# Context units in another order: the next unit's rows and rotary keys under the softmax, weighted sums in other banks

### Which function is being tuned?

```python
kv_c = kv @ W_kvc                      # latent rows, 256 wide
q_c = q @ W_dq
k_nope = (kv_c @ W_uk).reshape(b, lk, H, HD)
v = (kv_c @ W_uv).reshape(b, lk, H, HD)
k_rope = _rope(kv_c @ W_kr, lk)
scores = (einsum('bhqd,bkhd->bhqk', q_nope, k_nope) + einsum('bhqr,bkr->bhqk', q_rope, k_rope)) * scale
good = (k_ids <= qs) & (k_ids >= qs - LOOKBACK)      # LOOKBACK = 8
attn = softmax(where(good, scores, NEG))
out = einsum('bhqk,bkhd->bqhd', attn, v).reshape(b, lq, H * HD) @ W_o
```

### What was edited?

On TensorE the next unit's transposes and key product move ahead of the turn of this unit's probabilities, with the 16 latent steps cut 5, 7 and 4 instead of 6 and 10; the weighted sums go to the banks in which the gathered rows are turned (TURN) and no longer to the banks of the scores (SC). On VectorE the next unit's splits and the turn of its keys move ahead of the low part of this unit's probabilities; the split of the keys follows it. ScalarE takes the turned rows ahead of rounding the probabilities. GpSimd prepares the next unit's mask and queries ahead of the gather.

```diff
--- before.py
+++ after.py
@@ -417,11 +417,11 @@
                         g.tensor_copy(hi, src).then_inc(s.q_hi, 1)
 
                 def step(u, b, k, latents, gathers, follows):
-                    if gathers:
-                        gather(u + 2, b + 1, (k + 2) % SLOTS)
                     if follows:
                         hold(g, s.sc_read, u * 2 + 2, s.spare)
                         prepare(u + 1, b + k % 2, k + 1)
+                    if gathers:
+                        gather(u + 2, b + 1, (k + 2) % SLOTS)
 
                 g.wait_ge(s.idx_ready, 1)
                 prepare(0, 0, 0)
@@ -472,6 +472,9 @@
                     v.wait_ge(s.kr_free, u + 2)
                     v.tensor_tensor(kr[0:R], rp[:, 0], rp[:, 1], ALU.add)
                     v.tensor_tensor(kr[R:P], rp[:, 0], rp[:, 1], ALU.add).then_inc(s.kr_raw, 1)
+
+                def split_keys(u):
+
                     v.wait_ge(s.kr_hi, u + 1)
                     v.tensor_tensor(k2[:, 1], kr[:], k2[:, 0], ALU.subtract).then_inc(s.kr_lo, 1)
 
@@ -499,21 +502,25 @@
                     v.tensor_tensor(sc[:], sc[:], rs[:].unsqueeze(2).broadcast_to([P, UG, WIN]), ALU.mult).then_inc(s.prob_ready, 1)
 
                 def step(u, b, k, latents, gathers, follows):
-                    turn_keys(u)
                     v.wait_ge(s.gap_ready, u + 1)
                     v.scalar_tensor_tensor(mask[:], gap[:], 0.0, diag[:], ALU.min, ALU.add).then_inc(s.mask_ready, 1)
                     v.wait_ge(s.kg_hi, u + 1)
                     v.tensor_tensor(kg[1][:], kvg[k][:, :, 0:KVC], kg[0][:], ALU.subtract).then_inc(s.kg_lo, 1)
                     softmax(u)
+                    if follows:
+                        split_turned(u + 1)
+                        split_queries(u + 1, b + k % 2, k + 1)
+                        turn_keys(u + 1)
                     v.wait_ge(s.pT_hi, u + 1)
                     v.tensor_tensor(pT[1][:].rearrange("j g r -> j (g r)"), ps[PT][0:WIN, :],
                                     pT[0][:].rearrange("j g r -> j (g r)"), ALU.subtract).then_inc(s.pT_lo, 1)
                     if follows:
-                        split_turned(u + 1)
-                        split_queries(u + 1, b + k % 2, k + 1)
+                        split_keys(u + 1)
 
                 split_queries(0, 0, 0)
                 split_turned(0)
+                turn_keys(0)
+                split_keys(0)
                 each_step(v, step)
 
             @block.scalar
@@ -545,22 +552,27 @@
                     act.wait_ge(sem, count)
                     act.activation(kg[0][:], kvg[k % SLOTS][:, :, 0:KVC], ACT.Copy).then_inc(s.kg_hi, 1)
 
-                def step(u, b, k, latents, gathers, follows):
+                def round_keys(u):
+
                     act.wait_ge(s.kr_raw, u + 1)
                     act.activation(k2[:, 0], kr[:], ACT.Copy).then_inc(s.kr_hi, 1)
+
+                def step(u, b, k, latents, gathers, follows):
                     act.wait_ge(s.shifted, u + 1)
                     act.activation(sc[:], sc[:], ACT.Exp).then_inc(s.exp_done, 1)
+                    if follows:
+                        take_turned(u + 1)
                     act.wait_ge(s.turned, u + 1)
                     act.activation(pT[0][:].rearrange("j g r -> j (g r)"), ps[PT][0:WIN, :], ACT.Copy).then_inc(s.pT_hi, 1)
                     if follows:
-                        take_turned(u + 1)
+                        round_keys(u + 1)
                     if latents:
                         take_latents(u + 4, k % 2)
                     at_i = slice(k % 2 * UG * GQ, (k % 2 + 1) * UG * GQ)
                     for c in range(CC):
                         act.wait_ge(s.out_done, u * CC + c + 1)
                         act.activation(qa[:, c, at(b), :, at_i].rearrange("p b h (g q) -> p (b h) g q", q=GQ),
-                                       ps[SC[c]][:].rearrange("p (g h q) -> p h g q", g=UG, q=GQ), ACT.Copy).then_inc(s.out_taken, 1)
+                                       ps[TURN[c]][:].rearrange("p (g h q) -> p h g q", g=UG, q=GQ), ACT.Copy).then_inc(s.out_taken, 1)
                     if follows:
                         take_gathered(u + 1, k + 1)
 
@@ -569,6 +581,7 @@
                     take_latents(w, w % 2)
                 take_turned(0)
                 take_gathered(0, 0)
+                round_keys(0)
                 each_step(act, step)
 
             @block.tensor
@@ -613,7 +626,6 @@
 
                     pe.wait_ge(s.q_lo, u * (CC + 1) + CC + 1)
                     pe.wait_ge(s.kr_lo, u + 1)
-                    pe.wait_ge(s.out_taken, u * 2 + 2)
                     for m in range(UG):
                         out = ps[SC[m // 2]][:, m % 2 * 2 * WIN:(m % 2 + 1) * 2 * WIN].rearrange("p (s j) -> p s j", s=2)
                         rows = slice(m * P, (m + 1) * P)
@@ -640,27 +652,31 @@
                     for c in range(CC):
                         for m in range(UG):
                             for a, z in ((0, 0), (0, 1), (1, 0)):
-                                mm = pe.matmul(ps[SC[c]][:, m * P:(m + 1) * P], kg[a][:, m, c * P:(c + 1) * P], pT[z][:, m, :],
+                                mm = pe.matmul(ps[TURN[c]][:, m * P:(m + 1) * P], kg[a][:, m, c * P:(c + 1) * P], pT[z][:, m, :],
                                                start=(a == 0 and z == 0), stop=(a == 1))
                         mm.then_inc(s.out_done, 1)
 
                 def step(u, b, k, more, gathers, follows):
-                    keys(u)
-                    if more:
-                        latents(u + 4, k % 2, range(0, 6))
                     scores(u)
                     if more:
-                        latents(u + 4, k % 2, range(6, 2 * KC))
+                        latents(u + 4, k % 2, range(0, 5))
+                    if follows:
+                        pe.wait_ge(s.out_taken, u * 2 + 2)
+                        turn_gathered(u + 1, k + 1)
+                    if more:
+                        latents(u + 4, k % 2, range(5, 12))
+                    if follows:
+                        keys(u + 1)
                     turn_probabilities(u)
-                    if follows:
-                        pe.wait_ge(s.tab_taken, u * 2 + 2)
-                        turn_gathered(u + 1, k + 1)
+                    if more:
+                        latents(u + 4, k % 2, range(12, 2 * KC))
                     weighted(u)
 
                 for w in range(SLOTS):
                     latents(w, w % 2, range(0, 2 * KC))
                 turn_gathered(0, 0)
                 pe.wait_ge(s.wkr_lo, 1)
+                keys(0)
                 each_step(pe, step)
```

### What did one profiled run look like?

The page is one execution under the profiler, slowest core; times in us unless marked ns, Lnnn a source line. Parts: engine busy times, 40 slices in busy tenths (PEclk is TensorE's granted clock), DMA queues, the critical chain, the costliest instruction groups (busy, mean ns, idle before and its releaser), DMA issues. The chain is left out here.

```text
span 3788.7 us, 58581 instructions
## 1 busy us (share of the span) xinstructions
PE 3476.4 (92%) x18620; PEld 2879.8 (76%) x18620; DVE 2218.1 (59%) x3524; ACT 1634.6 (43%) x2828; POOL 715.8 (19%) x832
## 2 busy tenths in 40 slices
PE   7899697999788999997869999999999999999987
PEld 6788666788756555554458888888889999999886
DVE  4366432446532444541267766777777777777777
ACT  3233222323221123222146665556555666666665
POOL 0144100034300112111113331111111111221211
PEclk9998598999778999988979999999999999999999
DMA  3433032343124200004347777777778788888887
GB/s 98 146 106 106 14 120 100 108 136 119 42 90 163 89 17 22 11 11 157 116 153 222 227 219 222 236 236 238 242 244 252 248 262 259 259 268 277 273 300 252
DMA packets 225809, 631.00 MB, mean 167 GB/s; under 512 B 25328, under 2 KB 76944, under 8 KB 225712
## 3 DMA queue, kind: packets, MB, share of 16 engines
q1 hardware_dynamic: 188192, 510.58, 39.6%
q0 software_dynamic: 35408, 115.00, 12.4%
q10 hardware_dynamic: 2112, 4.19, 0.3%
HBM read 558.33 MB, written 71.45 MB: 166 GB/s over the span
## 5 line engine op out<-in xcount | busy, mean ns | idle before, releaser
L1769 PE MATMUL bank<-e_xT,e_gu_hi 128*128 128x512 f32 (+8 forms) x3696 | 767.4, 349 | 15.3 <-DVE e_xT L1655 7.6
L1769 PEld LDWEIGHTS bank<-e_xT,e_gu_hi 128*128 128x128 f32 x3696 | 612.9, 189 | 64.0 <-issue 13.0
L1648 DVE TENSOR_TENSOR e_gu_lo<-raw,e_gu_hi 128x1024 fp32r<-128x1024 f32 x468 | 563.3, 1224 | 115.8 <-ACT e_gu_hi L1706 111.1
L1706 ACT ACTIVATE e_gu_hi<-raw 128x1024 fp32r<-128x1024 f32 x468 | 485.2, 1052 | 118.0 <-DMA raw<-in_e_w 81.2
L1771 PEld LDWEIGHTS bank<-e_xT,e_gu_lo 128*128 128x128 f32 x3696 | 480.5, 191 | 14.5
L1771 PE MATMUL bank<-e_xT,e_gu_lo 128*128 128x256 f32 (+8 forms) x3696 | 485.7, 274 | 0.0
L1648 DVE TENSOR_TENSOR e_dn_lo<-raw,e_dn_hi 128x1024 fp32r<-128x1024 f32 x252 | 308.8, 1225 | 91.8 <-ACT e_dn_hi L1706 85.9
L1784 PE MATMUL bank<-e_dn_hi,e_hT 128*128 128x512 f32 x780 | 317.1, 407 | 6.7 <-POOL e_wcol L1613 6.7
L1786 PE MATMUL bank<-e_dn_hi,e_hT 128*128 128x512 f32 x780 | 308.9, 396 | 0.0
L1785 PE MATMUL bank<-e_dn_lo,e_hT 128*128 128x512 f32 x780 | 308.7, 396 | 0.0
L1706 ACT ACTIVATE e_dn_hi<-raw 128x1024 fp32r<-128x1024 f32 x252 | 265.1, 1052 | 29.1 <-DMA raw<-in_e_w 29.0
(11 more groups left out here) (317 smaller groups left out, 6057.9 us busy)
## 6 DMA issues: line engine op xcount, KB each, us to landing
raw<-in_e_w SPq DMA_DIRECT2D x720, 512.0 KB, 5.0
c_cT<-in_ctxT SPq DMA_DIRECT2D x32, 1024.0 KB, 5.8
q_hw<-in_head_w SPq DMA_DIRECT2D x32, 512.0 KB, 3.6
m_raw<-in_wo SPq DMA_DIRECT2D x64, 256.0 KB, 2.6
tmp_kvr<-c_row SPq DMA_DIRECT2D x32, 384.0 KB, 4.2
q_x<-in_x SPq DMA_DIRECT2D x8, 512.0 KB, 3.7
m_wv<-in_head_v SPq DMA_DIRECT2D x32, 128.0 KB, 2.0
m_x<-in_x SPq DMA_DIRECT2D x2, 2048.0 KB, 8.3
```

The lines of the kernel that those rows point to most:

```text
L1648: v.tensor_tensor(w_at(j)[1][:], raw_at(j)[:], w_at(j)[0][:], ALU.subtract).then_inc(s.w_lo, 1)
L1706: act.activation(w_at(j)[0][:], raw_at(j)[:], ACT.Copy).then_inc(s.w_hi, 1)
L1769: pe.matmul(out[:, :, 0:n], w[0][:, k, :], xT[:, k, :, 0:n], start=(k == 0), stop=False)
```

### How long did it take before?

| what | before |
|---|---|
| time, median of 3 | 3793.38 us (3793.32 to 3803.92) |
| profiled execution | 3790.36 us, span 3788.7 us |
| TensorE busy over the span | 3476.4 us, 92% |
| VectorE, ScalarE, GpSimd busy | 59%, 43%, 19% |
| mean granted TensorE clock | 0.936 |
| latent products (line 585), busy | 260.3 us in 1024 matmuls |
| steady stretch of a context stage (187.6 to 270 us): TensorE busy, clock | 76.65 of 82.40 us, 0.92 |
| end of a context stage (386 to 435 us): TensorE busy, clock | 34.37 of 49.00 us, 0.56 |

### What was predicted before the run?

TensorE was taken to bound the units with latents. Shorter waits (12 us), a better clock (12 us) and the tail (12 us) made 3793 - 36 = 3757 us, range 3730 to 3788.

### What happened to the run time?

The edit cost 0.65% of the run time.

| | before | after |
|---|---|---|
| time, median | 3793.38 us | 3821.97 us (3808.37 to 3833.25) |
| ratio | 1 | 1.0065, 95% interval 1.0035 to 1.0095 |
| span of the profiled execution | 3788.7 us | 3831.6 us |
| TensorE busy, 18620 matmuls in both | 3476.4 us | 3537.4 us |
| TensorE idle (span less busy) | 312.3 us | 294.2 us |

The kernel became slower by 0.65%, about 29 us. The profiled execution of after is the slowest of its five (3833.25 us), so its trace shows more of the loss than the median does.

A forecast was written before the change was run, and what follows sets the result against it.

The forecast's parts named there:

- What bounds the stage: Context stages, twelve units per half with latent products: TensorE bounds them, 76.65 of 82.4 us busy, at granted clock 0.92.
- The longer waits that were counted there: TensorE in the context stages: 10.2 us in 4 waits for the softmax, 4.4 us in 4 ahead of the scores.
- That only 0.2 of 0.7 us of the wait would stay: Wait ahead of the weighted sums for low probabilities: 0.2 of 0.7 us stays, giving back about 12 us over 24 units.
- The clock's term: TensorE in units with latents: with idle gaps mostly gone, the clock gives back half a microsecond per unit, 12 us.
- The way to slower that was named: Weighted sums beside next scores: clock falls to 0.56, 24 units pay up to 2 us each, near 3810 us; slower, chance 0.08.
- The end of each half: Last units, without latents: 2.8 us of key turning leave the chain, net 2 us for each of six units, 12 us.
- GpSimd's later gathers: GpSimd in the context stages: gathers start later but are needed a unit later still; no time was counted for them.

### Why was the prediction wrong?

The kernel was forecast at 3757 us, 36 us faster; it took 3822 us, 29 us slower.

**Main cause of the outcome.** The change puts the scores of a unit right behind the weighted sums of the unit before, some 5.5 us of short products (72 to 144 columns), and it leaves a gap of 0.61 us ahead of them, because VectorE turns the next unit's keys (1.9 us) before it gives the low part of the probabilities, for which the weighted sums wait. With the two together TensorE's clock spends far more of the time at its lower level (1.2 instead of 2.4 GHz): the mean granted clock in the stretch from 200 to 380 us is 0.79, where it was 0.90 before. The same 18620 matmuls keep TensorE busy 61 us longer, and the 18 us of idle time saved do not pay for that. The kernel before had the gap already (0.7 us) but not the short products side by side. Kernels that had one, both or neither of the two show it (clock and gap from 200 to 380 us, busy and idle time of TensorE over the whole kernel):

| kernel | gap ahead of the weighted sums | scores right behind them | clock | TensorE busy, idle | time |
|---|---|---|---|---|---|
| before | 0.7 us | no | 0.90 | 3476, 312 us | 3793 us |
| changed | 0.6 us | yes | 0.79 | 3537, 294 us | 3822 us |
| changed, five latent steps moved in between | 1.1 to 1.2 us, and another ahead of the key product | no | 0.87 | 3495, 324 us | 3823 us |
| changed, VectorE giving the low probabilities before it turns the keys | none | yes | 0.91 | 3481, 272 us | 3751 us |
| changed, three more latent steps ahead of the weighted sums | none | yes | 0.89 | 3474, 282 us | 3764 us |
| low probabilities first, two latent steps fewer ahead of the weighted sums | 0.6 us | yes | 0.77 | 3534, 294 us | 3832 us |
| low probabilities first and latents in between | none there, 0.8 to 0.9 us ahead of the key product | no | 0.98 | 3443, 295 us | 3741 us |

Closing the gap, from either side, brings back 58 to 71 us; opening it again costs 81 us, of which the wait itself is 15 us. In busy time the two causes nearly add up: the gap is worth 56 us with the short products together (3537 to 3481) and 52 us with them parted (3495 to 3443), the short products together 42 us with the gap (3537 to 3495) and 38 us without it (3481 to 3443). These are means: with the gap, one of the 24 intervals with latents still ran at full clock, and without it, 16 of 24 did not.

**What bounds the stage: right.** The forecast had TensorE as the limit in the units that carry latent products, with short gaps and a clock below full. With the gap closed and the short products parted, most of these units take 15.3 to 15.5 us at a clock of 0.98, against 16.8 to 17.2 us on average before. The longer waits that were counted there, for the softmax and ahead of the scores, lie mostly in the units without latents, but they were no term of the sum.

**That only 0.2 of 0.7 us of the wait would stay: this step failed.** The forecast put VectorE's turn of the next keys ahead of the low part of the probabilities and let 0.2 us of the wait ahead of the weighted sums remain. It measured 0.61 us. From the start of the turn of the probabilities on TensorE, VectorE starts the turn of the keys 0.2 us later and needs 1.9 us for it and 0.7 us for the low probabilities, and the weighted sums follow 0.14 us behind them; TensorE covers only 2.3 us of it (0.44 for the turn of the probabilities, 1.89 for four latent steps). Both lengths stood in the profile of before: the four pieces of a turn, 0.45 to 0.46 us each, and, at full clock, 0.23 us for a latent product. They were not laid against each other to a tenth of a microsecond. The clock's term hung on this size: with no gap left there the kernel took 3751 us, near the forecast.

**That the clock would give back 12 us with the gaps mostly gone: failed with it.** TensorE's busy time grew by 61 us instead. The gap that stayed was the one that matters, and the sum put the short products side by side at nothing, where they cost about 40 us of busy time. The rule used there, that the clock is lost where idle gaps come, was too simple as well: gaps of 0.8 to 0.9 us per unit between long products went with a clock of 0.98, one of 0.6 us ahead of 5.5 us of short products with 0.77 to 0.79. The Trainium skill, on the page TensorE: Matmul & The Clock Gate, section "A second HAM failure mode: psum-queue depth-cycling", tells of a kernel whose brief idle times between groups of matmuls let the clock swing between its levels. The trace agrees in that gaps of only 0.61 us, once per unit, went with a clock that fell and rose again in all but one of the 24 intervals with latents.

**The way to slower that was named: near in time, half right in its cause.** It gave about 3810 us for short products side by side with the clock falling under them, and the clock did fall there. Side by side alone, with the gap closed, they cost 38 us of busy time, but latents put between them opened gaps elsewhere, so that parting them took the kernel only from 3751 to 3741 us. With the gap open, parting them gave nothing (3823 us): 42 us less of busy time, but 30 us more of idle time (by the profiles; that of the changed kernel is of its slowest execution). The named way lacked the gap, which is worth more, and its chance was put far too low.

**The end of each half: right in sign, too small.** Two microseconds for each of six units, 12 us, were forecast for turning keys off the chain; it was 2.0 us for the first two intervals of each half (1.7 us once) and 4.3 us for the last, which has no successor's keys, together 16 us. The clock there is lower than the 0.56 that was read for it, from a stretch that still held part of a unit with latents: it is 0.50 in every interval without latents, in both kernels.

**GpSimd's later gathers: right, and more than harmless.** No new wait on them shows: TensorE waits 2.0 us for gathered rows at the start of each context stage, where it waited 2.1 and 3.0 us before. With the gather put ahead of the next unit's mask and queries again, and all else changed, the kernel took 3853 us, 31 us more: a gather that waits 14 us for rows from DRAM holds the next queries behind it, and VectorE then waits up to 4 us for these.

**The first unit of each half: not in the forecast.** It comes 4.5 and 3.1 us later than before. The scores, which now have no latents ahead of them, account for it: with five latent steps put ahead of the scores as the only edit, the first turn of the probabilities came 6.9 us earlier than in the changed kernel (194.54 against 201.48 us), and in the second half 6.6 us earlier, counted from the last turn of the first.

**Open.** It was not measured how the clock's fall depends on the length of the gap or of the run of short products; each is known at two or three points only. Why the clock falls for longer in some units than in others of the same kernel is open too.

### What carries over to other kernels?

When a reordering puts short matmuls together, work out to a tenth of a microsecond what is left to wait for ahead of them: a gap of 0.6 us there cost four to five times its length, through the clock (71 us back for 17 us of waiting, 81 us lost for 15). If a gap has to be somewhere, put it between long products (0.8 to 0.9 us per unit there went with a clock of 0.98), and look at what parting short products costs in waits elsewhere. And compare TensorE's busy time for the same count of matmuls: 3476 against 3537 us told at once that the clock, not the waiting, had taken the time.

### What did the runs show of the hardware?

The granted clock can fall with TensorE busy 97% of a stretch (173.91 of 180 us at 0.79 in the changed kernel). It even falls without a gap where short products run for 5.5 us, though less: 0.91 with TensorE busy all of the 180 us, and 0.98 with longer products put between them. The fall comes late: in the unit looked at, after the gap of 0.61 us the weighted sums ran for about 2 us at full clock before their matmuls went from 0.28 to 0.42 us.
